# The attention's output projection in fp32r passes, its first group moved into the last two attention steps

### What is the reference?

```python
attn_out = jnp.einsum('bhkn,bnhd->bkhd', attn, v).reshape(b, k_len, H)
attn_out = attn_out @ out_w + out_b + residual
out = rmsnorm(attn_out, postnorm_w)
out = jax.nn.gelu(out @ mlp_w1 + mlp_b1) @ mlp_w2 + mlp_b2
return out + residual
```

### Which lines change?

The projection uses the three fp32r passes, so `out_w` and the attention tile get high and low parts. `out_w` is loaded in channel mixing, where the bias products now run too (group 1), and split at attention step 22 (ScalarE) and sequence 7 (GpSimd). Group 0 is loaded four sequences before the end of the attention; its four projection chunks stand in the two tail steps. The residual is loaded into `mid` and added in place; the next group's tiles are loaded ahead of the wait for the output's store. The squares of four channel tiles are added by VectorE (`fold`), so the mean square is one product. In the MLP the projection stands behind step 6 instead of 3, the mean square behind step 9 instead of 7, and there are three `hid` buffers instead of four. Some weight loads start earlier, two later.

```diff
         mem.at(half_1_at)
-        attn, res_in, mid = (tile_ct(n) for n in ("attn", "res_in", "mid"))
-        square_c = attn
+        attn_s = mem.split("attn", [P, CT, GT])
+        attn_end = mem.word
+        mem.at(attn_end - CT * GT)
+        square_c, square_sum = tile_ct("square_c"), attn_s[2][:, 0, :]
+        assert mem.word == attn_end
+        mid_lo = tile_ct("mid_lo", GT, F32R)
...
             load_x3(1)
+            for n in (1, 2):
+                sp.wait_ge(cv_stored[n].sem, 16 * SEQS)
+            sp.wait_ge(ctx_full.sem, CHUNKS * SEQS)
+            sp.dma_start(w_o[2], rows(w_out)).then_inc(weights_in[2].sem, 16)
...
-            sp.dma_start(w_o, rows(w_out)).then_inc(weights_in[2].sem, 16)
...
+                if s == SEQS - 5:
+
+                    sp.wait_ge(k_full.sem, CT * GROUPS)
+                    for p in range(2):
+                        sp.wait_ge(o_stored[p].sem, 16 * 5)
+                    sp.dma_start(attn_s[2], group_cols(o_mid, 0)).then_inc(attn_in.sem, 16)
+                    sp.dma_start(mid, group_cols(x_mid, 0)).then_inc(attn_in.sem, 16)
                 if s == SEQS - 1:
 
-                    sp.wait_ge(k_full.sem, CT * GROUPS)
                     sp.wait_ge(v_full.sem, SEQS)
                     sp.wait_ge(lat_keys.sem, SEQS)
-                    for p in range(2):
-                        sp.wait_ge(o_stored[p].sem, 16 * 7)
-                    sp.dma_start(attn, group_cols(o_mid, 0)).then_inc(attn_in.sem, 16)
-                    sp.dma_start(res_in, group_cols(x_mid, 0)).then_inc(attn_in.sem, 16)
                     for n in range(EARLY_W):
                         load_mlp_w(n)
+                    sp.wait_ge(s_full.sem, STEPS - CT)
+                    load_mlp_w(3)
                 if s > 0:
                     store_o(s - 1)
...
+            sp.wait_ge(s_full.sem, STEPS)
+            load_mlp_w(4)
             store_o(SEQS - 1)
 
 
             for p in range(2):
                 sp.wait_ge(o_stored[p].sem, 8 * SEQS)
-            for n in range(EARLY_W, 2 * W_CHUNKS):
-                load_mlp_w(n)
-
-            def group_io(g, last):
-
-                sp.wait_ge(c_out.sem, 16 * g)
+            load_mlp_w(5)
+
+            for g in range(GROUPS):
+                if g + 1 < GROUPS:
+
+                    sp.wait_ge(cstd_ready.sem, cstd_ready.at(g))
+                    sp.wait_ge(mid_lo_set.sem, mid_lo_set.at(g))
+                    sp.dma_start(attn_s[2], group_cols(o_mid, g + 1)).then_inc(attn_in.sem, 16)
+                    sp.dma_start(mid, group_cols(x_mid, g + 1)).then_inc(attn_in.sem, 16)
+                if g == 0:
+                    for n in range(6, 2 * W_CHUNKS):
+                        load_mlp_w(n)
+                if g > 0:
+                    sp.wait_ge(c_out.sem, 16 * g)
                 sp.dma_start(res_out, group_cols(x_mid, g)).then_inc(out_in.sem, 16)
-                if not last:
-
-                    sp.wait_ge(cstd_ready.sem, cstd_ready.at(g))
-                    sp.wait_ge(resid_ready.sem, resid_ready.at(g))
-                    sp.dma_start(attn, group_cols(o_mid, g + 1)).then_inc(attn_in.sem, 16)
-                    sp.dma_start(res_in, group_cols(x_mid, g + 1)).then_inc(attn_in.sem, 16)
                 sp.wait_ge(out_ready.sem, out_ready.at(g))
                 sp.dma_start(group_cols(out, g), res_out).then_inc(c_out.sem, 16)
-
-            with sp.Fori(0, GROUPS - 1) as g:
-                group_io(g, False)
-            group_io(GROUPS - 1, True)
             sp.wait_ge(c_out.sem, 16 * GROUPS)
...
+
+            def out_biases():
+
+                await_weights(pe, "kv", 2)
+                i = VECS.index("v_b") * CT
+                for ct in range(CT):
+                    for kt in range(CT):
+                        last = mm(bank[7][:, ct:ct + 1], w_o[2][:, kt, ct * P:(ct + 1) * P], vec[:, i + kt:i + kt + 1], start=kt == 0, stop=kt == CT - 1)
+                last.then_inc(ob_full.sem, 1)
...
+                if g == 1:
+                    out_biases()
...
+            def out_chunk(ps, g, ct):
+
+                cols = slice(ct * P, (ct + 1) * P)
+                for kt in range(CT):
+                    last = exact(ps[:, 0:GT], (w_o[0][:, kt, cols], w_o[1][:, kt, cols]), (attn_s[0][:, kt, :], attn_s[1][:, kt, :]),
+                                 kt == 0, kt == CT - 1)
+                last.then_inc(oc_full.sem, 1)
+
+            def mean_square(ps, g):
+
+                pe.wait_ge(folded.sem, folded.at(g))
+                mm(ps[:, 0:GT], mean_ones, square_sum, start=True, stop=True).then_inc(ms_full.sem, 1)
+
+            def first_group(cts):
+
+                pe.wait_ge(wo_lo.sem, wo_lo.at(0))
+                pe.wait_ge(attn_lo.sem, attn_lo.at(0))
+                for ct in cts:
+                    out_chunk(bank[ct], 0, ct)
...
+                if M > STEPS:
+                    first_group((2, 3))
...
+                if M == STEPS:
+                    first_group((0, 1))
...
-            await_weights(pe, "kv", 2)
             pe.wait_ge(o_done.sem, STEPS)
+            mean_square(bank[7], 0)
 
             def project_out(g):
 
-                pe.wait_ge(attn_in.sem, 32 * g + 32)
+                pe.wait_ge(attn_lo.sem, attn_lo.at(g))
+                pe.wait_ge(cstd_ready.sem, cstd_ready.at(g - 1))
                 for ct in range(CT):
-                    ps = rf.claim(pe, g, ("o", ct))
-                    for kt in range(CT):
-                        last = mm(ps[:, 0:GT], w_o[:, kt, ct * P:(ct + 1) * P], attn[:, kt, :], start=kt == 0, stop=kt == CT - 1)
-                    rf.filled(last, ("o", ct))
-
-            def mean_square(g):
-                pe.wait_ge(sq_ready.sem, sq_ready.at(g))
-                ps = rf.claim(pe, g, "ms")
-                for kt in range(CT):
-                    last = mm(ps[:, 0:GT], mean_ones, square_c[:, kt, :], start=kt == 0, stop=kt == CT - 1)
-                rf.filled(last, "ms")
+                    if ct >= 2:
+                        pe.wait_ge(resid_ready.sem, resid_ready.at(g, ct - 1))
+                    out_chunk(bank[6 + ct % 2], g, ct)
 
             def mlp(g, first, last_group):
                 pe.wait_ge(mid_lo_set.sem, mid_lo_set.at(g))
...
                                 pe.wait_ge(out_ready.sem, out_ready.at(g, 0))
                             cols = slice(ct * P, (ct + 1) * P)
                             last = exact(bank[ct][:, 0:GT], (w_2[e // CT][0][:, e % CT, cols], w_2[e // CT][1][:, e % CT, cols]),
-                                         (hid_hi[e % 4], hid_lo[e % 4]), e == 0, e == FT - 1)
+                                         (hid_hi[e % HID], hid_lo[e % HID]), e == 0, e == FT - 1)
                         last.then_inc(hid_used.sem, 1)
-                    if not last_group and f == 3:
+                    if not last_group and f == 6:
                         project_out(g + 1)
-                    if not last_group and f == 7:
-                        mean_square(g + 1)
-
-            i = VECS.index("v_b") * CT
-            for ct in range(CT):
-                for kt in range(CT):
-                    last = mm(bank[5][:, ct:ct + 1], w_o[:, kt, ct * P:(ct + 1) * P], vec[:, i + kt:i + kt + 1], start=kt == 0, stop=kt == CT - 1)
-            last.then_inc(ob_full.sem, 1)
-            project_out(0)
-            mean_square(0)
+                    if not last_group and f == 9:
+                        mean_square(bank[6], g + 1)
+
...
+            def norm_c(g):
+                act.wait_ge(resid_ready.sem, resid_ready.at(g))
+                af(square_c, mid, ACT.Square).then_inc(sq_ready.sem, 1)
+
+            def root_c(g, first):
+                ps = bank[7] if first else bank[6]
+                act.wait_ge(ms_full.sem, ms_full.at(g))
+                af(std, ps[:, 0:GT], ACT.Sqrt, bias=eps[:, 1:2]).then_inc(cstd_ready.sem, 1)
+
+            def high_w(n):
+
+                w = mlp_w[n]
+                await_weights(act, "mlp", n)
+                af(w[0], w[2], ACT.Copy).then_inc(mlp_w_hi.sem, 1)
+
+            def high_mid(g):
+                act.wait_ge(mid_ready.sem, mid_ready.at(g))
+
+                act.wait_ge(hid_full.sem, hid_full.at(g, 0))
+                af(mid_hi, mid, ACT.Copy).then_inc(mid_hi_set.sem, 1)
+
+            def high_out_w():
+                await_weights(act, "kv", 2)
+                af(w_o[0], w_o[2], ACT.Copy).then_inc(wo_hi.sem, 1)
+
+            def high_attn(g):
+                act.wait_ge(attn_in.sem, 32 * g + 32)
+                af(attn_s[0], attn_s[2], ACT.Copy).then_inc(attn_hi.sem, 1)
+
+            def first_group(M):
+
+                if M == 22:
+                    high_out_w()
+                if M == STEPS - 8:
+                    high_attn(0)
+                if M == STEPS:
+                    high_w(0)
+
...
+                first_group(M)
...
-                    act.wait_ge(hid_lo_set.sem, hid_lo_set.at(g, max(f - 3, 0)))
```

(183 more changed lines are left out.)

### What did one profiled run look like?

The page is one execution under the profiler, slowest core; times in us unless marked ns, Lnnn a source line. Parts: engine busy times, 40 slices in busy tenths (PEclk is TensorE's granted clock), DMA queues, the critical chain, the costliest instruction groups (busy, mean ns, idle before and its releaser), DMA issues.

```text
span 1783.1 us, 25989 instructions
## 1 busy us (share of the span) xinstructions
PE 1579.6 (89%) x10096; PEld 1260.1 (71%) x10096; DVE 1039.2 (58%) x1788; ACT 709.5 (40%) x1486; POOL 507.5 (28%) x243
## 2 busy tenths in 40 slices
PE   4799999589888989888898878999999879999998
PEld 1678788467566666467777776676666658898998
DVE  3626535389778989756546535787778634222221
ACT  2343442323223333324324335877877623121211
POOL 0504314298777887700000011101000001111111
PEclk7698897889999999899998889999999889999999
DMA  4021210899999988611211116534434530202010
GB/s 165 19 93 37 74 74 19 255 278 277 280 274 263 277 263 249 210 60 54 93 56 37 56 66 173 127 107 112 116 103 105 189 116 1 74 1 74 0 37 19
DMA packets 133472, 217.53 MB, mean 122 GB/s; under 512 B 27120, under 2 KB 97392, under 8 KB 133360
## 3 DMA queue, kind: packets, MB, share of 16 engines
q1 hardware_dynamic: 113408, 162.88, 29.3%
q10 hardware_dynamic: 19952, 53.11, 10.4%
HBM read 159.08 MB, written 56.89 MB: 121 GB/s over the span
## 4 chain that ended last, share of the span: by engine, by line
PE 60%; DMA 13%; issue 10%; DVE 10%; ACT 4%; POOL 2%; ACTq 0%; SPq 0%; DVEq 0%; POOLq 0%
PE ps_all L759 15%; PE ps_all L760 14%; PE ps_all L761 13%; DMA ctx_raw<-ctxT 10%; PE ps_all L1070 3%; PE ps_all L1059 3%; PE ps_all L1145 3%; PE ps_all L1086 2%; DVE ring L1754 2%; DVE masked_s L1903 2%; DVE ps_all L1744 1%; POOL mixed_raw L1574 1%; DMA lat_raw<-x_mid 1%; DMA res_in<-x_mid 1%; ACT probs L1475 1%
## 5 line engine op out<-in xcount | busy, mean ns | idle before, releaser
L1617 POOL TENSOR_TENSOR ring<-ring,rec_in 128x1600 f32<-128x1600 f32 x64 | 232.3, 3631 | 78.4 <-DVE ring L1754 78.4
L1754 DVE TENSOR_TENSOR_SCAN ring<-rec_in,ps_all 128x400 f32<-128x400 f32 x256 | 238.7, 974 | 8.5
L1475 ACT ACTIVATE probs<-masked_s,row_min 100x472 f32<-100x472 f32 x256 | 174.3, 682 | 59.7 <-DVE row_min L1903 58.5
L1903 DVE CUSTOM_DVE_ANT_0 masked_s<-ps_all,mask_r 100x472 f32<-100x472 f32 x256 | 155.3, 644 | 61.6 <-PE ps_all L1059 61.6
L1744 DVE TENSOR_TENSOR ps_all<-ps_all,values 128x792 f32<-128x792 f32 x128 | 124.2, 970 | 77.9 <-ACT ps_all L1293 75.3
L1653 POOL TENSOR_TENSOR hid_hi<-hid,one 128x400 fp32r<-128x400 f32 x64 | 54.7, 855 | 350.4 <-ACT hid L1544 350.4
L1971 DVE TENSOR_TENSOR hid_lo<-hid,hid_hi 128x400 fp32r<-128x400 f32 x64 | 36.8, 575 | 200.7 <-POOL hid_hi L1653 200.7
L1544 ACT ACTIVATE hid<-ps_all,vec 128x400 f32<-128x400 f32 x64 | 38.1, 596 | 258.4 <-PE ps_all L761 258.4
L1574 POOL TENSOR_TENSOR mixed_raw<-mixed_raw,ext 128x1600 f32<-128x1600 f32 x16 | 67.6, 4259 | 205.7 <-DVE mixed_raw L1704 205.7
L1070 PE MATMUL ps_all<-heads_sb,probs 100*124 100x100 f32 x1024 | 111.1, 251 | 9.7 <-ACT pT L1481 7.3
L759 PE MATMUL ps_all<-w_cv_hi,ctx_hi 128*124 128x512 f32 (+1 forms) x192 | 89.3, 465 | 28.9 <-ACT v_out L1332 28.9
(11 more groups left out here) (279 smaller groups left out, 3954.9 us busy)
## 6 DMA issues: line engine op xcount, KB each, us to landing
values<-rec_mid ACTq DMA_DIRECT2D x126, 400.0 KB, 7.0
rec_mid<-rec_out SPq DMA_DIRECT2D x16, 800.0 KB, 3.6
rec_in<-rec_mid SPq DMA_DIRECT2D x16, 800.0 KB, 6.9
v_mid<-v_out SPq DMA_DIRECT2D x48, 248.0 KB
val_sb<-v_mid SPq DMA_DIRECT2D x16, 744.0 KB
k_mid<-k_out SPq DMA_DIRECT2D x64, 182.0 KB, 6.1
key_sb<-k_mid SPq DMA_DIRECT2D x16, 728.0 KB, 5.9
ctx_raw<-ctxT SPq DMA_DIRECT2D x16, 722.0 KB, 17.0
```

The lines of the kernel that those rows point to most:

```text
L1475: af(probs[M % 2 * 4 + a][0:LEN, 0:KEYS], masked_s[a][0:LEN, :], ACT.Exp, bias=row_min[0:LEN, M % 2, a:a + 1], scale=-1.0, accum_out=row_s ...
L1617: tt(ring[U % RING], ring[U % RING], spread(rec_in[T % CT][:, 2, :], 1, 4), ALU.mult).then_inc(weighed.sem, 1)
L1754: last = v.tensor_tensor_scan(ring[U % RING][:, i, :], w, bank[i][:, 0:GT], 0.0, ALU.mult, ALU.add)
L1903: v.tensor_tensor_reduce(masked_s[a][0:LEN, :], bank[a][0:LEN, 0:KEYS], mask_r[s % 2][0:LEN, :], 1.0, MASKED, ALU.add, ALU.min, accum_out= ...
```

### How long did it take before?

| what | value |
|---|---|
| median of 3 runs | 1788.47 us (1787.52 to 1791.03) |
| the profiled execution | 1784.91 us, its span 1783.1 us |
| TensorE busy | 1579.6 us, 89% of the span |
| ScalarE / VectorE / GpSimd busy | 709.5 / 1039.2 / 507.5 us |
| chain that ended last | TensorE 60%, DMA 13%, issue 10%, VectorE 10% |
| attention's end to MLP, 1413.0 to 1447.8 us | TensorE busy 22.71 of 34.80 us, clock 0.76 |
| ScalarE, high part of a 128x2048 weight / of a 128x1600 tile | 1909 ns / 1534 ns |
| VectorE, low part of a 128x2048 weight / of a 128x1600 tile | 2287 ns / 1826 ns |
| VectorE reciprocal and scaling in the first group's chain | 2.66 us, 2.28 us |
| TensorE idle in the MLP until a weight's low part was set | 2.6 us |

### What did the forecast say?

TensorE, or a chain in which TensorE waits, was taken as the bound. Loop 12.8 plus first group 11, less 3.4 for attention copies and 4 for bias products, gave 16.4 us less: 1772 us, range 1762 to 1781.

### What happened to the run time?

About level: a run takes 0.29% less time than it did.

The changed kernel takes 1783.17 us in the median of 20 runs (1774.89 to 1787.98), the kernel before 1787.62 us in runs on the same chip. The ratio is 0.9971, 95% interval 0.9958 to 0.9984: a gain of 4.5 us, where 16 were forecast, and a time above the forecast range of 1762 to 1781 us. The profiled execution took 1779.53 us, its span is 1777.7 us against 1783.1 before.

The account below looks back on a forecast made before the run.

Parts of the forecast that it names:

- a loop over the MLP's groups 12.8 us shorter: MLP loop, three groups: cheaper projection and mean square save 12 us, load waits 3.4, less 2.6 for an exposed split.
- a first group 11 us shorter: Between last attention step and MLP: bias products leave, passes enter the tail steps; about 23 us in place of 34.1.
- costs of 3.4 us in the attention: Attention steps: ScalarE, nearly full, gets a 1.9 us and a 1.5 us copy, 3.4 us in all.
- the second weight chunk's split loses its cover: 2.6 us: MLP: the projection moves behind step 6, leaving this split exposed; costs 2.6 us, as the one exposed wait of before.
- About 4 of their 6.52 us: Channel mixing: the bias products moved there cost about 4 of their 6.52 us, as TensorE has little idle time.
- The feared way to slower: Half-clock tail passes, early loads and splits: first group gains nothing, attention loses 15 us; 1795 us; slower by over 0.2%: 0.03.
- 3.4 of load waits: MLP loop: the residual's load no longer waits for the output store, giving back 3.4 us of idle time.

### Why was the prediction wrong?

The forecast was 1772 us, from a loop over the MLP's groups 12.8 us shorter, a first group 11 us shorter, and costs of 3.4 us in the attention and 4 us in channel mixing. Measured were 1783.2 us, 4.5 less than before and not 16.4. Of the 11.9 us between the two, the first group's MLP holds 7.9, the stretch ahead of it 3.2 and channel mixing 3.1; the attention and the later groups came out 1.9 and 0.7 better than forecast.

**The main cause is the first group's MLP.** The MLP's weights are split there while it runs: ScalarE writes the high part, VectorE the low part, and TensorE waits where the low part comes late. The forecast counted one more exposed split, 2.6 us, against 4 us gained by the cheaper projection and mean square, so 1.4 us less in all. Measured, this stretch got 6.5 us longer, 88.5 to 95.0. The failed step is "the second weight chunk's split loses its cover: 2.6 us". It priced the split alone and did not follow the order in which ScalarE and VectorE reach it. The change put the squares of the next group on ScalarE right ahead of the high part of the weights (1.53 us before 1.80 us). It also put a table load and the root on ScalarE (1.28 + 0.60 us), then reciprocal and scaling on VectorE (2.66 + 2.75 us), ahead of the last split's low part (2.21 us). Both engines took these pieces in the order of the program, so TensorE waited 8.2 us for weights instead of 2.6. In the Trainium skill the page PSUM — Partial Sum Buffer, section "Engine vs sequencer instructions", calls the queues of these engines strict FIFO; the chain here agrees, with 7.3 us of normalization ahead of a 2.21 us split that needed none of it.

The step also had the wrong chunk and the wrong cover. The split at step 4, which the projection covered before, brings no wait after. The wait that is new stands at step 8. There the kernel before had the mean square, 2.69 us, behind which TensorE went on at once, and its one wait stood at step 12. Its chain shows both places:

```profile
1493.90 0.38 PE ps_all L759
...
1509.91 1.91 ACT w_hi L1527
1511.85 2.30 DVE w_lo L1945
1514.19 0.45 PE ps_all L759
```

Behind each of the two waits after, the passes took 0.33 us and not 0.18: 18 and 13 of them, about 4.7 us (31 times 0.15), the granted clock being 0.51 and 0.50 there. So 5.6 us of waits and 4.7 of clock, less 4 gained, make the 6.3 us that the stretch shows as 6.5.

With the weights split two steps earlier and nothing else changed, this stretch took 81.4 us and the kernel 1767.1 us, a ratio of 0.9885 against the 0.9971 of the change. With the next group's normalization moved behind the splits instead, it took 89.0 us and the kernel 1777.9 us: the two waits were 2.6 us each, so the lost cover alone cost the 2.6 us of the forecast, and the stretch stayed 1.9 us above the forecast as eleven passes behind the first wait were slow. That shows both halves of the cause: the order, and the lost cover.

**Bias products: right in kind, too small.** "About 4 of their 6.52 us" was to stay in channel mixing. The stage got 7.1 us longer, more than the products had cost before, and with the products left out it took 210.1 us, as before the change. The products themselves take 5.39 us, and the ten passes behind them 3.4 us instead of 2.0. The forecast gave as its reason that TensorE has little idle time in this stage. It has 27.8 us of 210.3, 20.2 of them in three waits for the low part of `xr`, and all its waits were as long after as before: the products stood at another point, where TensorE had work, and fell into none of them. Moving them there gained nothing, as they were one serial piece in either place. Whether they would cost less right ahead of a wait for `xr` was not tried.

**First group: direction right, size off.** Between the last attention step and the MLP 11 us were to go, and 7.8 went. The fold took 2.78 us in this chain and not 1.9, the mean square 1.69 and not 0.75, and a second weight split of 2.20 us stood ahead of the last low part, where the forecast had one. The gain came without the tail steps: with the four projection chunks run after the last attention step the stretch took 32.1 us against 32.4. What made it shorter is that the bias products left (6.52 us) and that 48 passes, 9.1 us in that variant, replaced 13.01 us of products. The feared way to slower, tail passes at the half clock, came only for the first few: from the fifth on they took 0.18 us.

**Attention: overstated.** Two copies on ScalarE, called nearly full, were to cost 3.4 us. ScalarE's busy time rose by that, from 254.1 to 257.4 us, but it was busy for only 79% of the 64 steps, and TensorE for 94%. The steps took 321.1 us before and 322.6 after, but 320.0 to 323.2 in four variants of the changed kernel that hold the same copies. No cost can be told from this.

**What held.** In the other three groups of the MLP, 2 us for each of two projections, 2 for each of two mean squares and 3.4 of load waits make 11.4 us, and 12.1 came. The load waits are gone: the trace after shows no wait of TensorE there.

### What carries over to other kernels?

When work is moved between steps of a pipelined loop, read for each engine what will then stand directly ahead of the piece that TensorE needs next; an engine that is mostly idle still delays it if the order is wrong. Prepare operands a step or two before they are needed, and place work that nobody waits for behind them. A serial piece moved to a point where TensorE has work keeps its price, whatever idle time the rest of that stage has, and may add the clock's.

### What did the runs show of the hardware?

- Waits cost more than their own time, through TensorE's clock: after the two waits of the changed kernel's first MLP group, which TensorE spent 4.0 and 4.2 us idle, passes took 0.33 us for 6.1 and 4.4 us before they took 0.18 again, 4.7 us more than at the higher clock. In two variants with the same waits fewer passes were slow, and the stretch was 0.8 and 1.9 us shorter. With the next group's normalization moved behind the splits, two waits of 2.6 us were each followed by a first pass of 0.45 us and more at 0.18, and one of them, 1.6 us later, by ten at 0.33. The Trainium skill's page TensorE: Matmul & The Clock Gate, section "What's actually happening", names two states of the clock, 1.2 and 2.4 GHz; the passes here agree, 0.33 or 0.18 us but for the first behind a wait and single ones where the clock changes.
- Products with a single column did not keep the clock up here: 16 of them in a row (32 instructions), 5.39 us long in the chain, were followed by passes at 0.33 us, with no idle gap between. The granted clock was 1.00 right ahead of them, 0.66 over them and 0.54 over the ten passes behind. With the products left out the same passes took 0.18 us from the second on.
- The VectorE sum of four tiles of 400 took 2.95 us in the MLP's loop, a subtraction over the same 1600 elements 1.82 us. The page VectorE: DVE Perf Modes of the Trainium skill, section "Rules for kernel authors", calls this kind of reduction the engine's slowest operation. It is slower than the subtraction here, but the reciprocal of only 400 elements took 2.66 us, so for each element that was the slower one. In the loop, where VectorE has time, the fold paid: one product of 0.67 us took the place of four of 2.69 us, and TensorE did not wait for the sum. In the first group's chain it did not pay: 2.78 us of fold and a 1.69 us product replaced a mean square of 2.97 us.
